# An adder convolution behind a blur: Relu features, four-filter units, and statistics moved to ScalarE

## The diff under test

Every feature is now either max(q, w) on VectorE or relu(q - w) on ScalarE; both need the same sum of q, so that any engine may make any feature. VectorE makes 224 features a chunk and ScalarE 64. A unit is 4 filters, eight units a chunk, in two alternating PSUM sums and two `res` buffers. The sum of q is made once a chunk, kept as two bf16 parts, and added to each unit by identity matmuls, as is the x1 that VectorE added before. ScalarE evicts the units (128 x 1024) and makes the statistics of x and x1: the sum of x and both sums of squares as passes of 128 x 4096, the sum of x1 along with the x1 tiles, which are now written one at a time. There are two x buffers, and the blur's matmuls go one by one to the steps, one feature a step, 144 a half. The preparation ahead takes the statistics of the next group while the blur of this one runs. GpSimd's small steps stay.

```diff
-FU = 8
+FU = 4
+UNITS = C // FU
 TAPS = 9
+PER_UNIT = FU * TAPS
+HALF = UNITS * PER_UNIT // 2
 FEAT = ROWS * QP
 XT = (ROWS + 2) * QP
 QUAD = 4
-RPB = ROWS // QUAD
+SETS = 2
+RPB = ROWS // QUAD // SETS
 UNIT_COLS = RPB * W
 
 
-MAKERS = "DDDADDDA"
-N_D, N_A = MAKERS.count("D"), MAKERS.count("A")
-D_SLOTS, A_SLOTS = 4, 3
+
+MAKERS = (
+    "DDDADDDADDDDADDDDADDDADDDADDDADDDDAD",
+    "DDADDDADDDDADDDADDDADDDDADDDADDDADDD",
+    "DDADDDDDDADDDADDDADDDADDDDADDDADDDAD",
+    "DDDDADDDDADDDADDDADDDADDDADDDDDADDDA",
+    "DDDADDDADDDDADDDADDDADDDADDDADDDDADD",
+    "DADDDADDDDADDDADDDADDDDADDDADDDADDDD",
+    "DADDDDDDADDDADDDADDDADDDDADDDADDDADD",
+    "DDADDDDDADDDADDDADDDADDDDADDADDDDDAD",
+)
+ORDER = "".join(MAKERS)
+N_D, N_A = ORDER.count("D"), ORDER.count("A")
+D_SLOTS, A_SLOTS = 4, 2
...
-    sel = np.zeros((BANDS, C, FU + 1, FU, BANDS))
+    mean_sq = np.full((P, P), 1.0 / P / GROUP_N)
+
+    sel = np.zeros((BANDS, C, SETS, FU + 1, SETS, FU, BANDS))
     for b in range(BANDS):
-        for f in range(FU):
-            sel[b, :, f, f, b] = (-2.0 if MAKERS[f] == "D" else -1.0) / Q_SCALE
-            if MAKERS[f] == "D":
-                sel[b, :, FU, f, b] = 1.0 / Q_SCALE
-
-    band_sum = np.zeros((BANDS, C, QUAD, FU, BANDS))
+        for s in range(SETS):
+            for f in range(FU):
+                sel[b, :, s, f, s, f, b] = -2.0 / Q_SCALE
+            sel[b, :, s, FU, s, :, b] = -1.0 / Q_SCALE
...
-        X_STATS_STEPS = (1, 2)
-        MEAN_STEPS = (3, 9, 51, 57)
-        COPY_STEPS = (6, 12, 54, 60)
-        CENTRE_STEP = 15
-        BLUR_STEPS = (18, 20, 21, 23, 25, 26, 28, 30, 31, 33, 35, 36, 38, 40, 41, 43)
-        X1_STEPS = (27, 34, 40, 46)
-        X1_STATS_STEPS = (31, 38, 44, 50)
-        QUANTISE_STEP = 65
-        CLIP_STEP = 70
-        Q_STEPS = (tuple(range(1, 18, 2)), tuple(range(54, 71, 2)))
+        FINISH_AT = 1
+        EVICT_AT = 6
+        S_STEPS = (106, 110, 114, 118, 122, 126, 130, 134, 138)
+        S_HI_STEP = 8
+        S_TAKE_STEP = 10
+        S_LO_STEP = 13
+        MEAN_STEPS = (79, 86, 114, 121)
+        COPY_STEPS = (85, 91, 119, 126)
+        CENTRE_STEP = 133
+        BLUR_STEPS = (1, 3, 5, 7, 9, 11, 13, 15, 17, 19, 21, 23, 25, 27, 29, 31, 34, 36, 38, 40, 42, 44, 46, 48, 50, 52, 54, 56, 58, 60,
+            62, 64, 67, 69, 71, 73, 75, 77, 79, 81, 83, 85, 87, 89, 91, 93, 95, 98)
+        X1_STEPS = (17, 29, 42, 55, 67, 80, 93, 106)
+        QUANTISE_STEP = 136
+        CLIP_STEP = 141
+        FIRST_MEANS = (26, 30, 4, 7)
+        X_SUM_STEP = 70
+        X_SQUARE_STEP = 76
+        X1_SQUARE_STEP = 110
...
+            for g in range(AHEAD):
+                if g:
+                    store_x1(g - 1, (g - 1) % 2)
+                    next_x(g - 1, (g - 1) % 2, g + 1)
+                    store_q(g - 1)
+                halo_second(g, g % 2)
+                halo_first(g + 1, (g + 1) % 2, 8 * g + 8)
...
+            junk = q_out[:, :, 2:2 + W]
+
+            def x1_tile(g, p, i):
+                if i == 0:
+                    act.wait_ge(coefs1_ready, g + 1)
+                act.wait_ge(tile_blurred, 8 * g + i + 1)
+                nc.scalar.activation(xin[:, p, i, 2:2 + W], blurred[:, (i + 2) % BLUR_BANKS, :], ACT.Identity,
+                                     bias=coef1[:, p, 1:2], scale=coef1[:, p, 0:1], accum_out=x1_part[:, i:i + 1]).then_inc(x1_ready, 1)
+
+            def x_sum(g, p):
+                act.wait_ge(x_loaded, 16 * g + 16)
+                if not (isinstance(g, int) and g < 2):
+                    act.wait_ge(q_stored, 32 * (g - 1))
+                nc.scalar.activation(junk, xin[:, p, :, 2:2 + W], ACT.Identity, scale=-1.0 / GROUP_N,
+                                     accum_out=x_stats[:, 0:1]).then_inc(act_step, 1)
+
+            def x_square(g, p):
+                act.wait_ge(act_step, 1 if isinstance(g, int) and g == 0 else 2 * g)
+                nc.scalar.activation(junk, xin[:, p, :, 2:2 + W], ACT.Square, bias=x_stats[:, 0:1],
+                                     accum_out=x_stats[:, 1:2]).then_inc(x_seen, 1)
+
+            def x1_square(g, p):
+                act.wait_ge(x1_ready, 8 * g + 8)
+                nc.scalar.activation(x1_junk[:, :], x1_part[:, :], ACT.Identity, scale=-1.0 / GROUP_N,
+                                     accum_out=x1_stats[:, 0:1]).then_inc(act_step, 1)
+                act.wait_ge(act_step, 2 * g + 3)
+                if not (isinstance(g, int) and g == 0):
+                    act.wait_ge(q_stored, 32 * g)
+                nc.scalar.activation(junk, xin[:, p, :, 2:2 + W], ACT.Square, bias=x1_stats[:, 0:1],
+                                     accum_out=x1_stats[:, 1:2]).then_inc(x1_seen, 1)
+
+            def quantise(g, p):
+                act.wait_ge(coefs2_ready, g + 1)
+                nc.scalar.activation(q_int[:, :, 2:2 + W], xin[:, p, :, 2:2 + W], ACT.Identity,
+                                     bias=coef2[:, 1:2], scale=coef2[:, 0:1]).then_inc(q_int_ready, 1)
+
+            def evict_unit(unit, u):
+                act.wait_ge(unit_done, unit + 1)
+                nc.scalar.activation(res[:, u % 2, :], sums[:, u % 2, :], ACT.Identity, bias=bias[:, u:u + 1]).then_inc(sums_free, 1)
+
+            def keep_s_hi(k):
+                act.wait_ge(s_summed, k + 1)
+                nc.scalar.activation(s_hi[:, :], blurred[:, 0:2, :].rearrange("p a w -> p (a w)"), ACT.Identity, scale=-1.0).then_inc(s_hi_ready, 1)
+
+            def keep_s_lo(k):
+                act.wait_ge(s_rest, k + 1)
+                nc.scalar.activation(s_lo[:, :], blurred[:, 0:2, :].rearrange("p a w -> p (a w)"), ACT.Identity, scale=-1.0).then_inc(s_lo_ready, 1)
+
+            act.sem_inc(sums_free, 2)
...
+            def iteration(k, prep):
...
-                                act.wait_ge(feat_a_free, made + tap * N_A + a + 1)
-                                nc.scalar.activation(feat_a[:, turn % A_SLOTS, :], xt[:, bass.ds(source + (tap // 3) * QP, FEAT)], ACT.Abs,
-                                                     bias=neg_qw[:, bass.ds(wcol + f * TAPS + tap, 1)]).then_inc(feat_a_ready, 1)
...
+                made = act.snap(k * N_A)
+                a = 0
+                for i, who in enumerate(ORDER):
+                    u, at = i // PER_UNIT, i % PER_UNIT
+                    tap, f = at // FU, at % FU
+                    half, step = i // HALF, i % HALF
+                    if who == "A":
+                        slot, used = A_TABLE[a]
+                        wait_counted(act, feat_a_free, made + (used + A_SLOTS))
+                        nc.scalar.activation(feat_a[:, slot, :], xt[:, bass.ds(source + (tap // 3) * QP, FEAT)], ACT.Relu,
+                                             bias=neg_qw[:, (u * FU + f) * TAPS + tap:(u * FU + f) * TAPS + tap + 1]).then_inc(feat_a_ready, 1)
+                        a += 1
+                    if at == EVICT_AT:
+                        if u:
+                            evict_unit(UNITS * k + (u - 1), u - 1)
+                        elif prep:
+                            with act.If(k):
+                                evict_unit(UNITS * k - 1, UNITS - 1)
+                        else:
+                            evict_unit(UNITS * k - 1, UNITS - 1)
+                    if half == 0 and step == S_HI_STEP:
+                        keep_s_hi(k)
+                    if half == 0 and step == S_LO_STEP:
+                        keep_s_lo(k)
+                    if prep:
+                        prep_step(2 * k + half + AHEAD, half, step)
...
-            def see_tiles(first, last, seen=None):
-                for i in range(first, last):
-                    ins = nc.vector.bn_stats(stats6[:, i, :], xin[:, i, 2:2 + W])
-                if seen is not None:
-                    ins.then_inc(tiles_seen, 1)
-                    wait_counted(dve, tiles_seen, seen)
-                    nc.vector.bn_aggr(stats[:, :], stats6[:, :, :].rearrange("p t s -> p (t s)")).then_inc(part_stats, 1)
-
-            def x_stats_first(g):
-                dve.wait_ge(x_loaded, 16 * g + 16)
-                see_tiles(0, 4)
-
-            def x_stats_second(g):
-                see_tiles(4, 8, 2 * g + 1)
-
-            def x1_stats(g, pair):
-                dve.wait_ge(x1_ready, 4 * g + pair + 1)
-                see_tiles(2 * pair, 2 * pair + 2, 2 * g + 2 if pair == 3 else None)
...
-            def finish(unit, quarter):
-
-                dve.wait_ge(feat_a_free, (unit + 1) * (TAPS * N_A) + A_SLOTS)
-                dve.wait_ge(res_loaded, (unit + 1) * (16 * QUAD))
-                nc.vector.scalar_tensor_tensor(out=res[:, :], in0=sums[:, :], scalar=bias[:, bass.ds(quarter, 1)], in1=res[:, :],
-                                               op0=ALU.add, op1=ALU.add).then_inc(sums_free, 1)
...
+                    if who == "D":
+                        slot, used = D_TABLE[d]
+                        dve.wait_ge(feat_d_free, made + (used + D_SLOTS))
```

(219 more changed lines are left out.)

513 lines of the change are left out of this document (215 added, 298 removed).

## The program it belongs to

```python
def reference(x, w):                       # x (8, 32, 512, 512) f32, w (32, 32, 3, 3) f32
    x = x + blur5x5(group_norm(x, G=16))   # separable Gaussian, reflected border
    q = clip(round(128 * group_norm(x, G=16)), -127, 127)
    qw = clip(round(w / weight_scale), -127, 127)
    # out[n,f,i,j] = -sum over 32 channels and 9 taps of |q patch - qw[f]|
    return x + adder_conv3x3(q, qw) / 128  # padding 1
```

## The kernel as it stood

| what | value |
|---|---|
| median of 3 runs | 35816.33 us (35815.07 to 35818.43) |
| profiled execution | 35817.33 us, span 35815.5 us |
| TensorE matmul busy | 27271.8 us (76%) |
| VectorE busy | 33610.0 us (94%) |
| ScalarE busy | 33582.4 us (94%) |
| GpSimd busy | 3811.1 us (11%) |
| DMA, mean | 40 GB/s |

### One profiled run, no edit

How to read it: one execution, slowest core, us unless ns; L and a number is a source line. 1 busy time by engine, 2 the same in 40 slices (tenths; PEclk the granted TensorE clock), 3 DMA queues, 4 the chain that set the end, 5 groups by cost and what they waited for, 6 DMA issues and landing times.

```text
span 35815.5 us, 798950 instructions
## 1 busy us (share of the span) xinstructions
PE 27271.8 (76%) x345606; PEld 10808.4 (30%) x345606; DVE 33610.0 (94%) x17302; ACT 33582.4 (94%) x5266; POOL 3811.1 (11%) x1668
## 2 busy tenths in 40 slices
PE   6677777777777777877777777777777777766666
PEld 2233333333333333333333333333333333322222
DVE  1399999999999999999999999999999999999999
ACT  1399999999999999999999999999999999999999
POOL 0011111111111111111111111111111111100000
PEclk7899999999999999999999999999999999999999
DMA  2111111111111111111111111111111111101110
GB/s 66 61 45 37 44 44 38 44 42 40 44 40 42 44 40 42 42 41 43 42 39 45 41 40 45 39 41 45 39 41 45 39 41 45 39 21 23 23 23 19
DMA packets 541866, 1450.46 MB, mean 40 GB/s; under 512 B 54496, under 2 KB 186080, under 8 KB 464736
## 3 DMA queue, kind: packets, MB, share of 16 engines
q1 hardware_dynamic: 538464, 1395.50, 14.3%
HBM read 691.70 MB, written 672.14 MB: 38 GB/s over the span
## 4 chain that ended last, share of the span: by engine, by line
PE 37%; DVE 34%; issue 23%; ACT 4%; DVEq 1%; DMA 1%; SPq 0%; POOL 0%; ACTq 0%; POOLq 0%
DVE feat_d L577 31%; PE sums L662 21%; PE blurred L643 12%; ACT feat_a L423 4%; PE blurred L647 3%; DVE res L546 2%; DVE stats L493 1%; DVEq L576 1%; DMA xin<-x 0%; PE sums L671 0%; ACT q_int L401 0%; PE blurred L628 0%; DVE q_int L528 0%; SPq L236 0%; DVEq L577 0%
## 5 line engine op out<-in xcount | busy, mean ns | idle before, releaser
L423 ACT ACTIVATE feat_a<-xt,neg_qw 128x8224 bf16 x4608 | 32547.2, 7153 | 28.0 <-DMA xt<-q_scratch 27.7
L577 DVE TENSOR_SCALAR feat_d<-xt,qw 128x8224 bf16 x13824 | 31527.6, 2355 | 858.4 <-PE sums L662 831.8
L662 PE MATMUL sums<-feat_d,sel 128*32 128x512 bf16 x221184 | 14991.4, 402 | 6909.1 <-DVE feat_d L577 5193.9
L662 PEld LDWEIGHTS sums<-feat_d,sel 128*32 128x32 bf16 x221184 | 5407.0, 101 | 16312.1 <-DVE feat_d L577 8704.8
L662 PE MATMUL sums<-feat_a,sel 128*32 128x512 bf16 x73728 | 5132.4, 400 | 1051.4 <-ACT feat_a L423 1041.1
L643 PE MATMUL blurred<-xin,cst 128*128 128x512 f32 x8192 | 4226.8, 640 | 44.0 <-DVE centre L523 44.0
L662 PEld LDWEIGHTS sums<-feat_a,sel 128*32 128x32 bf16 x73728 | 1965.1, 100 | 3504.0 <-ACT feat_a L423 1568.4
L362 POOL TENSOR_TENSOR sp<-stats,moment 128x1 f32<-128x1 f32 x256 | 468.4, 1830 | 20795.8 <-DVE moment L516 20795.8
L671 PE MATMUL sums<-xt,sel 128*32 128x512 bf16 x36864 | 2410.5, 381 | 0.0
L493 DVE BATCH_NORM_STATS2 stats<-xin 128x6 f32<-128x512 f32 x2048 | 1285.2, 680 | 1075.1 <-ACT xin L396 926.4
L396 ACT ACTIVATE xin<-blurred,sp 128x1024 f32<-128x1024 f32 x512 | 616.8, 1205 | 1721.0 <-PE blurred L647 1721.0
(11 more groups left out here) (44 smaller groups left out, 1538.9 us busy)
## 6 DMA issues: line engine op xcount, KB each, us to landing
xin<-x SPq DMA_DIRECT2D x129, 2048.0 KB, 9.2
x_scratch<-xin SPq DMA_DIRECT2D x128, 2048.0 KB, 7.4
res<-x_scratch SPq DMA_DIRECT2D x1024, 256.0 KB, 4.9
out<-res SPq DMA_DIRECT2D x1024, 256.0 KB, 4.0
xt<-q_scratch SPq DMA_DIRECT2D x256, 578.2 KB, 8.7
q_scratch<-q_int SPq DMA_DIRECT2D x256, 514.0 KB, 4.7
halo<-xin SPq DMA_DIRECT2D x2560, 12.0 KB
cst<-consts SPq DMA_DIRECT2D x1, 980.0 KB, 5.5
```

The lines of the kernel that those rows point to most:

```text
L423: nc.scalar.activation(feat_a[:, turn % A_SLOTS, :], xt[:, bass.ds(source + (tap // 3) * QP, FEAT)], ACT.Abs, bias=neg_qw[:, bass.ds(wcol ...
L577: nc.vector.tensor_scalar(feat_d[:, turn % D_SLOTS, :], xt[:, bass.ds(source + (tap // 3) * QP, FEAT)], qw[:, bass.ds(wcol + f * TAPS + ta ...
L662: ins = nc.tensor.matmul(sums[32 * j:32 * j + 32, r * W:(r + 1) * W], sel[:, f, :], feat[:, slot, at:at + W], start=(tap == 0 and f == 0), ...
```

## A guess before measuring

VectorE and ScalarE were taken to share the limit in chunks with preparation, VectorE setting the pace after. 35816 - 830 + 40 - 470 gave about 34560 us, 34500 with a perhaps rising clock; range 34000 to 35250 us.

## On the chip

The kernel now needs 3.9% less time.

The kernel after takes 34389.79 us (median of 4 runs, 34380.84 to 34440.52), against 35816.68 us before in the same comparison: ratio 0.9605, 95% interval 0.9588 to 0.9621. It is 1427 us faster.

The account below looks back on a forecast made before the run.

Parts of the forecast that it names:

- the 55 chunks: Chunks with preparation: 524 us each, 15 less than before, so -0.83 ms over 55.
- the preparation ahead: Before the chunks: a group falls from 86 to about 60 us, 18 x -26 = -0.47 ms.
- the 9 chunks without preparation: Chunks without preparation: VectorE sets 224 x 2.29 = 513 us, 5 more each, +0.04 ms over 9.
- its clock: Preparation ahead: the clock perhaps rises, taking the total from about 34560 to 34500 us.
- The forecast's sum: Chunk with preparation: VectorE 525 - 31 + 18 = 512 us, ScalarE 506 us; VectorE sets the pace.
- waits of the fixed order: Chunk with preparation: 12 us added to VectorE's 512, with two ScalarE slots left, giving 524 us.
- The rival: Chunks: ScalarE idles 1.9 us at each of some 36 further jobs; 575 us a chunk, about 37300 in all; slower 0.09.
- the blur's 54 us: Preparation ahead: of 86 us a group, the blur keeps TensorE busy some 54 us.
- said to have slack: Chunks with and without preparation: TensorE has slack in both.

## Review

### Why the prediction was right, and where its terms were off

**Outcome and main cause.** The kernel became 1427 us faster (34389.79 us, ratio 0.9605), where 34500 us in a range of 34000 to 35250 was forecast. 1047 us of it came from the 55 chunks with preparation, 539.1 to 520.1 us each, and 385 us from the preparation ahead. In those chunks the main cause is less work for both of the engines that make features, together: VectorE's busy time fell from 524.7 to 513.1 us a chunk and ScalarE's from 524.1 to 503.9. With the same reductions made by shortening statistics and ScalarE's features in the old kernel, in the old order and with its single set of sums, a chunk took 527.2 us: 11.9 of the 19.0 us. The other 7.1 us are waits that the new order and buffers removed: VectorE waited 13.7 us a chunk for TensorE before, 13.5 in that run, and 5.3 in the changed kernel. TensorE's mean granted clock rose as well, from 0.94 to 0.97 in this stage. It isn't what took the waits away: in the old kernel with both engines relieved it was 0.96, and VectorE's waits stayed. How the 7.1 us divide between the new order and the buffers was not separated.

**How near the forecast came** is in part luck. For the 55 chunks 830 us of gain were forecast and 1047 came, and the 9 chunks without preparation were taken 38 us too dear. Of these 255 us, 145 were balanced by too large a gain forecast for the preparation ahead (470 us and 60 for its clock, against 385).

**The two parts aren't independent.** With the changed kernel cut back to one set of sums a chunk took 535.9 us, though both engines had the lower work. TensorE then waited 3.6 us at each eviction of 1.1 us, since ScalarE comes to it only between features of 7.1 us. So evictions that stand where they do in ScalarE's order need the second set; another place for them was not tried. Likewise, with the old 216 to 72 division of the features in the changed kernel, ScalarE was 98.9% busy and the kernel took 37000.2 us, slower than before the change. Each move pays for another: statistics and evictions leave VectorE, 8 features leave ScalarE (7.1 us each there, 2.3 us on VectorE), and sums of q that fit every engine's features let the division be 224 to 64.

**Work of a chunk.** The forecast's sum had VectorE at 512 us (measured 513) and ScalarE at 506 (504), and named VectorE as the one that sets the pace. That held: with three passes of ScalarE's statistics cut short, which took 20 us a chunk from it, a chunk took 520.9 us against 520.1.

**Waits of a chunk.** On top of VectorE's work, 12 us a chunk were forecast for waits of the fixed order; 7.0 is measured (520.1 - 513.1), so the term was 5 us a chunk or 0.27 ms too large. It was an allowance near the old 14 us, and the second set of sums did not enter it: with one set in the changed kernel the waits were 22 us (535.9 - 513.5). The Trainium skill ("TensorE: Matmul & The Clock Gate", section "HAM oscillation — how this bites in real kernels") reports a matmul kernel in which doubling the PSUM buffer gave no further gain. This case differs: here the second set is worth 894 us (35283.73 against 34389.79 us).

**The rival**, by which the kernel was to become slower, was that ScalarE would idle 1.9 us at each of its 36 further jobs, 68 us a chunk. It waited for TensorE 15.0 us a chunk (685.3 + 138.5 us over 55), most of it at 160 of the 440 evictions, and those waits lie in its slack. It did not wait for blurred tiles, as the old kernel's ScalarE did for 15.0 us a chunk. Issuing the blur's matmuls in threes again brought back 0.7 us a chunk of that wait (34327.63 us in all), so the finer spreading isn't the reason; what is, was not tried.

**Preparation ahead.** Forecast was 60 us a group and -0.47 ms; it is 65.8 us (1185.1 over 18, with the setup) and -385 us. A further 60 us were forecast for TensorE's clock. Its mean granted clock did rise in this stage, from 0.76 to 0.87, but TensorE's busy time fell by only 32 us (963 to 932). Its idle time fell from 607 to 253 us. The term assumed that all but the blur's 54 us of TensorE would nearly hide. The row beside it shows only part of those (484.1 us, 35 a group), but the old stage bears them out: 963 us over 18. TensorE still idles 14 us a group, 8.5 of it until ScalarE's sum of squares of x is there. The waits of TensorE for statistics in the first 1000 us, before (11.5 groups) and after (15.2 groups):

```profile
PE blurred L628 <- DVE stats L497: 266.8, 23, 21.5
```

```profile
PE scal L715 <- ACT q_int L476: 127.7, 15, 13.0
```

Before, TensorE waited twice a group, for the statistics of x and of x1, together 23 us a group; after, once, 8.5 us. Over the whole stage that is 412 and 158 us, so these waits make up 254 of the 385 us. Taking the next x's statistics after the blur in the changed kernel cost only 85 us. How the other 300 us divide between the second x buffer, the squares of x1 beside the next blur and the rest was not tried.

**Chunks without preparation.** Forecast was +5 us each, measured +0.2. The term set 513 us of VectorE's features in the new kernel (224 of 2.29 us) against 508 us of ScalarE's in the old one (72 of 7.04 us, which is 507). The old stage took 510.4 us a chunk and the new one 510.6, or 2.28 us for each of the 224 features.

**TensorE** was said to have slack, and it has (427 us busy of 520), but it was not relieved either. The sum of q fell from 37.7 to 9.6 us a chunk (2410.5 and 616.7 us over 64 chunks), while the new identity matmuls cost about 28 us. That figure counts the matmuls of the first bf16 part like those of the second (419.5 us over 64 chunks), since the trace holds only half of them, and adds 981.6 us for x1.

### What to carry to other kernels

Where two engines share a pool of work and both are near full, count both together: a move pays if the sum falls and the rest can be balanced again, and relief of one alone ends at the other (in the old kernel VectorE relieved of 12 us gave 7, and ScalarE relieved of 20 us as well gave 12). Before a short job goes to an engine whose own instructions are long, give its input a second buffer; the cost is not the job but the instruction that it stands behind. Stages of a trace, cut at the same events, show what totals hide: here two stages gained and one did not move.

### What the runs showed of the hardware

Two kinds of GpSimd's steps on one column took 189 and 193 ns while VectorE was mostly idle (0 to 1000 us of the kernel after):

```profile
L417 POOL TENSOR_TENSOR coef<-moment,coef 128x1 f32<-128x1 f32 x47 | 8.9, 189 | 8.4 <-POOL coef L417 8.4
L417 POOL TENSOR_TENSOR spread<-spread 128x1 f32<-128x1 f32 x31 | 6.0, 193 | 5.5 <-POOL spread L417 5.5
```

The same groups among VectorE's features, 20000 to 22000 us:

```profile
L417 POOL TENSOR_TENSOR coef<-moment,coef 128x1 f32<-128x1 f32 x24 | 40.8, 1702 | 4.3 <-POOL coef L417 4.3
L417 POOL TENSOR_TENSOR spread<-spread 128x1 f32<-128x1 f32 x16 | 27.8, 1740 | 2.9 <-POOL spread L417 2.9
```

1702 to 1740 ns is within one VectorE feature of 2358 ns. The Trainium skill ("SBUF — State Buffer", section "Who interferes with whom") says that VectorE in its two-port modes and GpSimd share a port pair that one holds for a whole instruction while the other blocks. The ratio of nine between these rows agrees, but whether the features run in such a mode no run here shows. Two other kinds of step took longer than a feature there, 3681 and 3842 ns (555 and 190 ns ahead), and that isn't explained. It cost VectorE little: its features took 2358 ns on average in that stretch, and 2349 ns between 32000 and 34000 us, where GpSimd is idle.

Identical code for the chunks took 520.1 us a chunk in the changed kernel and 518.4 with only the preparation ahead altered (the next x's statistics taken after the blur). So differences of 1 to 2 us a chunk, some 90 us in all, rank no two variants here.
